# A graph network layer: edge inputs stored once and read three times, weight parts copied inside SBUF, metadata on ACT's queue, and unread products on TensorE

**Profiler page.** One profiled execution on the slowest core, in us unless ns is written; L12 is line 12 of the kernel. 1 busy time (PEld: TensorE's weight loads), 2 busy tenths in 40 slices (PEclk: granted clock), 3 DMA queues, 4 the chain that ended last, 5 costly groups with the idle time before them and its releaser, 6 DMA issues.

```text
span 546.3 us, 15688 instructions
## 1 busy us (share of the span) xinstructions
PE 497.5 (91%) x5282; PEld 376.0 (69%) x5282; DVE 389.6 (71%) x1123; ACT 342.8 (63%) x636; POOL 125.0 (23%) x196
## 2 busy tenths in 40 slices
PE   0499999999999999999999999999589999999983
PEld 0387888887878787878787888888465555556541
DVE  4577787877777777787778777777666666766653
ACT  0276666666666666666666666666266877788752
POOL 5622020202020202020202000000034544455441
PEclk9999999999999999999999999999789999999997
DMA  3726322212131313130313133130000100010001
GB/s 100 224 53 181 114 76 68 76 51 93 36 100 33 104 32 111 32 112 32 112 32 112 32 97 109 32 97 0 2 1 14 32 20 21 19 39 21 19 20 38
DMA packets 41081, 34.10 MB, mean 62 GB/s; under 512 B 3647, under 2 KB 39291, under 8 KB 41059
## 3 DMA queue, kind: packets, MB, share of 16 engines
q1 hardware_dynamic: 40203, 33.56, 20.3%
q10 hardware_dynamic: 856, 0.27, 0.2%
HBM read 19.11 MB, written 14.71 MB: 62 GB/s over the span
## 4 chain that ended last, share of the span: by engine, by line
PE 70%; DVE 10%; ACT 6%; issue 5%; POOL 4%; DMA 3%; DVEq 1%; SPq 0%; POOLq 0%
PE ps L862 33%; PE ps L882 11%; PE ps L893 7%; PE ps L867 6%; PE ps L973 4%; PE ps L853 4%; PE ps L961 3%; POOL yrstd L576 3%; ACT o_sb L492 2%; DVE u L650 2%; ACT nrm L470 2%; DVE ybn L786 2%; ACT z L463 1%; DVE bn L743 1%; DVE y L780 1%
## 5 line engine op out<-in xcount | busy, mean ns | idle before, releaser
L862 PE MATMUL ps<-w2t,h 128*128 128x128 f32 x1664 | 213.2, 282 | 0.0
L862 PEld LDWEIGHTS ps<-w2t,h 128*128 128x128 f32 x1664 | 195.6, 193 | 1.2 <-issue 0.9
L653 DVE SCALAR_TENSOR_TENSOR h<-ps,relu 128x512 f32<-128x512 f32 x208 | 133.9, 685 | 72.7 <-ACT relu L414 72.7
L414 ACT ACTIVATE relu<-ps 128x512 f32<-128x512 f32 x208 | 112.9, 595 | 103.4 <-PE ps L867 103.4
L410 ACT ACTIVATE h<-ps 128x1024 f32<-128x1024 f32 x104 | 106.0, 1020 | 3.9 <-PE ps L853 3.9
L882 PE MATMUL ps<-h,onehot 128*32 128x129 f32 x1664 | 67.6, 279 | 7.3 <-DVE accT L687 7.3
L534 POOL TENSOR_TENSOR ea_part<-ea_sb,zero_pc 128x384 bf16<-128x384 f32 x13 | 13.0, 1002 | 234.3 <-DMA ea_sb<-in_ea 234.3
L882 PEld LDWEIGHTS ps<-h,onehot 128*32 128x32 f32 x1664 | 39.9, 109 | 34.7 <-issue 34.5
L853 PE MATMUL ps<-a,w 54*128 54x512 bf16 x208 | 39.9, 380 | 14.0 <-DMA a<-parts_dram 12.9
L650 DVE SCALAR_TENSOR_TENSOR u<-z 107x512 f32<-107x512 f32 (+3 forms) x52 | 35.3, 697 | 24.3 <-ACT z L463 22.9
L893 PE MATMUL ps<-oh,d_sb 128*128 128x96 f32 x208 | 48.3, 314 | 1.6 <-DVE accT L687 1.6
(11 more groups left out here) (80 smaller groups left out, 499.6 us busy)
## 6 DMA issues: line engine op xcount, KB each, us to landing
parts_dram<-ea_part SPq DMA_DIRECT2D x39, 288.0 KB, 3.0
a<-parts_dram SPq DMA_DIRECT2D x104, 108.0 KB
out<-o_sb SPq DMA_DIRECT2D x11, 256.0 KB, 2.3
ea_sb<-in_ea SPq DMA_DIRECT2D x13, 192.0 KB, 3.4
gdst<-in_dst_g SPq DMA_DIRECT2D x1, 416.0 KB
dst_sb<-in_dst_t SPq DMA_DIRECT2D x1, 416.0 KB, 5.3
wu<-in_wu1t SPq DMA_DIRECT2D x1, 214.0 KB
base_b<-base_dram SPq DMA_DIRECT2D x1, 208.0 KB, 3.3
```

The lines of the kernel that those rows point to most:

```text
L414: act.activation(relu2[:, j % 2, g, :], ps[:, z2_bank(j, g), :], ACT.Relu, scale=1.0 - SLOPE)\
L653: return dve.scalar_tensor_tensor(out=out_, in0=z, scalar=SLOPE, in1=relu, op0=ALU.mult, op1=ALU.add)
L862: pe.matmul(ps[:, z2_bank(j, g), t * P:(t + 1) * P], h1[:, j % 2, g, t * P:(t + 1) * P], w2t[:, :], start=t == 0, stop=False, skip_group_c ...
```

**Starting point.**

| | before |
|---|---|
| median of 3 runs | 548.3 us (548.25 to 549.57) |
| profiled execution, its own time | 548.35 us |
| span of that execution | 546.3 us |
| mean granted TensorE clock | 0.984 of full speed |
| PE busy | 497.5 us (91%) |
| DVE busy | 389.6 us (71%) |
| ACT busy | 342.8 us (63%) |
| POOL busy | 125.0 us (23%) |
| DMA traffic over the span | 34.10 MB, mean 62 GB/s |

**Task.**

```python
h = _leaky(edge_attr @ Wm1.T + bm1)      # 5 -> 128
h = _leaky(h @ Wm2.T + bm2)              # 128 -> 128
msg = h @ Wm3.T + bm3
aggr = jax.ops.segment_sum(msg, dst, num_segments=x.shape[0])
cat = jnp.concatenate([x, aggr], axis=-1)
mu = jnp.mean(cat, axis=-1, keepdims=True)
var = jnp.mean((cat - mu) ** 2, axis=-1, keepdims=True)
nrm = (cat - mu) * jax.lax.rsqrt(var + 1e-05) * ln_g + ln_b
u = _leaky(nrm @ Wu1.T + bu1)            # 256 -> 214
u = _leaky(u @ Wu2.T + bu2)              # 214 -> 172
out = _layernorm(x + (u @ Wu3.T + bu3))  # 172 -> 128, all float32
```

**Patch.**

- `parts_dram` holds each of the three parts once (18 rows and not 54). One store carries all of a piece; every load reads each row three times into neighbouring partitions, and a load that took both 512-edge stretches of a chunk is now two, so that a chunk has four loads.
- The split weights are computed on 18 partitions and copied from SBUF to SBUF into `w54`, on ACT's queue and on SP's; the trip through DRAM is gone. The first-layer weights come from a second matmul against the identity, which POOL builds earlier, and not from a load.
- The metadata transfers move from SP's queue to ACT's, and `meta_row` is filled from `gm` directly. The three rows of `b2row` are loaded on SP's queue.
- ACT runs one small activation early, and TensorE runs 12 products of 128x128x128 in float32, which nobody reads, once the weight parts are ready and before it waits for `w54`.
- Counts of semaphores follow. Declarations of semaphores and the same edit of the path for unsorted targets, which these inputs do not take, are left out here.

```diff
         def sem(name):
             return ctx.enter_context(nc.semaphore(name))
-        parts_dram = nc.dram_tensor("parts_dram", [PIECES, K54, PIECE], BF16)
-        wparts_dram = nc.dram_tensor("wparts_dram", [3 * R, 2 * D], BF16)
+        parts_dram = nc.dram_tensor("parts_dram", [PIECES, 3 * R, PIECE], BF16)
         base_dram = nc.dram_tensor("base_dram", [TURNS * STRIPS], I32)
-        meta_dram = nc.dram_tensor("meta_dram", [TURNS, 2], I32)
...
         ident = sb("ident", [P, P])
         iota = sb("iota", [P, WIN])
         pidx = sb("pidx", [P, 1])
-        w1n = sb("w1n", [P, R])
-        w1t = sb("w1t", [R, D])
-        b2row = sb("b2row", [R, D])
-        wres = sb("wres", [R, 2, D])
-        wpart = sb("wpart", [R, 3, 2, D], BF16)
+        w1n = sb("w1n", [P, 3, R])
+        b2row = sb("b2row", [3 * R, D])
+        wres = sb("wres", [3 * R, 2, D])
+        wpart = sb("wpart", [3 * R, 3, 2, D], BF16)
         w54 = sb("w54", [P, 2, D], BF16)
         w2t = sb("w2t", [D, D])
         w3t = sb("w3t", [D, D])
...
             for j in range(LAG):
                 step(TURNS + j, j, lambda n, j=j: n > j)
+        def load_w54(eng, g):
+            eng.wait_ge(wsplit, 7)
+
+            eng.dma_start(w54[HALF * g:HALF * g + K54, :, :], wpart[:, :, :, :]).then_inc(w54_in, 16)
+
         def node_steps(step, first, last):
             for s in range(first, last + 1):
                 step(s, s % 2, lambda q, s=s: 0 <= s + q < SUPERS)
...
         def _(sp):
             sp.dma_start(gdst[:, :, :], dst_g.rearrange("p (a e) -> p a e", a=STRIPS)).then_inc(gdst_in, 16)
             sp.dma_start(ea_sb[:, :], ea[0]).then_inc(ea_in, 16)
+            sp.wait_ge(b2row_zero, 1)
+            for n in range(3):
+                sp.dma_start(b2row[R * n + DE:R * (n + 1), :], bm2.rearrange("(a p) -> a p", a=1)).then_inc(b2row_in, 16)
             sp.dma_start(dst_sb[:, :], dst_t).then_inc(dst_in, 16)
             def store_parts(q):
                 sp.wait_ge(parts_ready, q + 1)
-                for p in range(3):
-                    rows = parts_dram[bass.ds(q, 1), 3 * R * p:3 * R * (p + 1), :]
-                    sp.dma_start(rows.rearrange("q (rep r) n -> (q rep) (r n)", rep=3)
-                                 .rearrange("rep (x c) -> x rep c", x=P),
-                                 ea_part[:, p, :].unsqueeze(1).to_broadcast([P, 3, PC])).then_inc(parts_out, 16)
+                sp.dma_start(parts_dram[bass.ds(q, 1), :, :].rearrange("q (p r) n -> (q p) (r n)", p=3)
+                             .rearrange("p (x c) -> x p c", x=P), ea_part[:, :, :]).then_inc(parts_out, 16)
             def load_piece(q):
                 sp.dma_start(ea_sb[:, :], ea[bass.ds(q, 1), :, :].rearrange("q p c -> (q p) c")).then_inc(ea_in, 16)
-            sp.wait_ge(meta_step, 1)
-            sp.dma_start(base_dram.ap().rearrange("(p a) -> p a", a=STRIPS), rmin[:, :]).then_inc(base_out, 16)
-            sp.wait_ge(meta_step, 8)
-            sp.dma_start(meta_dram.ap(), gm[:, :]).then_inc(meta_out, 16)
-            sp.wait_ge(base_out, 16)
-            sp.dma_start(base_b[:, :], base_dram.ap().partition_broadcast(P)).then_inc(base_in, 16)
-            sp.wait_ge(meta_out, 16)
-            sp.dma_start(meta_row[:, :, :].rearrange("a i k -> a (i k)"), meta_dram.ap().rearrange("(a i) k -> a (i k)", a=1)).then_inc(meta_in, 16)
             store_parts(0)
             load_piece(1)
+            load_w54(sp, 1)
             def load_late():
                 for dst, src in [
...
                     if free:
                         sp.wait_ge(s2_done[g], (q - 1) * BODY + 2 * k + 2)
-                    sp.dma_start(a54[HALF * g:HALF * g + K54, k, :].rearrange("r (u e) -> r u e", u=2),
-                                 parts_dram[bass.ds(q, 1), :, k * 2 * TE:(k + 1) * 2 * TE]
-                                 .rearrange("q r (u g e) -> (q r) u g e", u=2, g=2)[:, :, g, :])\
-                        .then_inc(chunk_in[k], 16)
-
-            sp.wait_ge(parts_out, 48)
+                    for u in range(2):
+                        e0 = (2 * k + u) * TE + g * GE
+                        sp.dma_start(a54[HALF * g:HALF * g + K54, k, u * GE:(u + 1) * GE],
+                                     parts_dram[bass.ds(q, 1), :, e0:e0 + GE].rearrange("q r e -> (q r) e")
+                                     .unsqueeze(1).to_broadcast([3 * R, 3, GE])).then_inc(chunk_in[k], 16)
+
+            sp.wait_ge(parts_out, 16)
             for k in range(CHUNKS):
                 load_chunk(0, k, False)
...
             general = sp.value_load(flag[0:1, 0:1], min_val=0, max_val=1)
             with sp.If(general < 1):
                 def feed(q, store, load):
-                    sp.wait_ge(parts_out, 48 * (q + 1))
+                    sp.wait_ge(parts_out, 16 * (q + 1))
                     load_chunk(q, 0, True)
                     load_chunk(q, 1, True)
                     if store:
...
         @block.scalar
         def _(act):
-            act.dma_start(w1n[:, 0:DE], wm1).then_inc(weights_in, 16)
-            act.dma_start(w1n[:, DE:R], bm1.rearrange("(p a) -> p a", a=1)).then_inc(weights_in, 16)
-            act.dma_start(w1t[0:DE, :], wm1t).then_inc(weights_in, 16)
-            act.dma_start(w1t[DE:R, :], bm1.rearrange("(a p) -> a p", a=1)).then_inc(weights_in, 16)
+            act.dma_start(w1n[:, :, 0:DE], wm1.unsqueeze(1).to_broadcast([P, 3, DE])).then_inc(weights_in, 16)
+            act.dma_start(w1n[:, :, DE:R], bm1.rearrange("(p b a) -> p b a", a=1, b=1).to_broadcast([P, 3, 1]),
+                          allow_slow_non_contiguous=True).then_inc(weights_in, 16)
             act.dma_start(w2t[:, :], wm2t).then_inc(weights_in, 16)
-            act.wait_ge(b2row_zero, 1)
-            act.dma_start(b2row[DE:R, :], bm2.rearrange("(a p) -> a p", a=1)).then_inc(b2row_in, 16)
-
-            act.wait_ge(wsplit, 6)
-            act.dma_start(wparts_dram.ap().rearrange("(k r) n -> r k n", r=R),
-                          wpart[:, :, :, :].rearrange("r k h n -> r k (h n)")).then_inc(wparts_out, 16)
-            act.wait_ge(wparts_out, 16)
-            for g in range(2):
-                act.dma_start(w54[HALF * g:HALF * g + K54, :, :].rearrange("k h n -> k (h n)"),
-                              wparts_dram.ap().partition_broadcast(3)).then_inc(w54_in, 16)
+
+            act.wait_ge(meta_step, 1)
+            act.dma_start(base_dram.ap().rearrange("(p a) -> p a", a=STRIPS), rmin[:, :]).then_inc(base_out, 16)
+            act.wait_ge(meta_step, 8)
+            act.dma_start(meta_row[:, :, :], gm[:, :]).then_inc(meta_in, 16)
+            act.wait_ge(base_out, 16)
+            act.dma_start(base_b[:, :], base_dram.ap().partition_broadcast(P)).then_inc(base_in, 16)
+
+
+            act.wait_ge(consts, 1)
+            act.activation(warm[:, :], iota[:, 0:ST], ACT.Relu)
+
+            load_w54(act, 0)
             act.wait_ge(flag_ready, 1)
             general = act.value_load(flag[0:1, 0:1], min_val=0, max_val=1)
...
                       allow_small_or_imprecise_dtypes=True).then_inc(consts, 1)
             pool.iota(pidx[:, :], pattern=[[0, 1]], base=0, channel_multiplier=1,
                       allow_small_or_imprecise_dtypes=True).then_inc(consts, 1)
+            pool.memset(ident[:, :], 0.0).then_inc(pool_ident, 1)
+            pool.wait_ge(pool_ident, 1)
+            pool.affine_select(out=ident[:, :], in_=ident[:, :], compare_op=ALU.not_equal, fill=1.0,
+                               base=0, pattern=[[-1, P]], channel_multiplier=1).then_inc(pool_ident, 1)
             pool.memset(zero_pc[:, :], 0.0).then_inc(split_step, 1)
             def split_piece(q, first):
                 pool.wait_ge(split_step, 3 * q + 1)
                 pool.wait_ge(ea_in, 16 * (q + 1))
                 if not first:
-                    pool.wait_ge(parts_out, 48 * q)
+                    pool.wait_ge(parts_out, 16 * q)
                 pool.tensor_tensor(ea_part[:, 0, :], ea_sb[:, :], zero_pc[:, :], ALU.add).then_inc(split_step, 1)
                 pool.wait_ge(split_step, 3 * q + 2)
                 pool.tensor_tensor(ea_sb[:, :], ea_sb[:, :], ea_part[:, 0, :], ALU.subtract).then_inc(split_step, 1)
...
             pool.memset(h2[:, :, :, D:W], 1.0).then_inc(ones_ready, 1)
             pool.memset(half[:, :], -0.5).then_inc(consts, 1)
             pool.memset(eps[:, :], EPS).then_inc(consts, 1)
-            pool.memset(ident[:, :], 0.0).then_inc(pool_ident, 1)
-            pool.wait_ge(pool_ident, 1)
-            pool.affine_select(out=ident[:, :], in_=ident[:, :], compare_op=ALU.not_equal, fill=1.0,
-                               base=0, pattern=[[-1, P]], channel_multiplier=1).then_inc(pool_ident, 1)
-            pool.wait_ge(wsplit, 6)
+            pool.wait_ge(wsplit, 7)
             for n in range(NB):
                 pool.memset(accT[:, n * WIN:(n + 1) * WIN], 0.0).then_inc(acc_zero, 1)
             pool.memset(x_sb[:, NT - 1, :], 0.0).then_inc(x_zero, 1)
...
```

(40 more changed lines are left out.)

**Estimate beforehand.** The prediction took TensorE, busy for 91% of the span, as the limit from its first edge product on. It summed 548.3 - 3.1 (earlier first chunk) - 0.9 (faster second-layer products) = 544.3 us, between 542.2 and 546.2 us.

**Effect.** New time over old: 1.005, so close to no change.

The changed kernel takes 551.23 us (median of 9 runs, 549.57 to 553.21) against 548.32 us of the kernel before (9 runs, 546.93 to 549.57). The ratio is 1.005, with a 95% interval of 1.0031 to 1.007: it is slower by 2.9 us. The forecast was 544.3 us.

What follows compares the result with a forecast made beforehand.

Steps and rivals of the forecast that it cites:

- The prologue, up to the first edge product, is shorter by about 3.1 us: Before the first edge product: one early store brings chunk 0 at about 17.4 us, 3.1 us earlier than 20.5.
- The landing of the store: In the prologue: the store of piece 0 goes out at about 10.1 us and lands near 13.2 us.
- the 2.59 us of a load: In the prologue: transfer time added after the fourth issue, out at 14.8 us, so chunk 0 is there at about 17.4 us.
- An issue costs 0.38 us: On SP's queue: a chunk's four issues, not two, take 3.04/8 = 0.38 us each; the fourth is out at 14.8 us.
- The doubled loads arrive late: Rival, at every piece: TensorE waits 0.5 us in each of 12 pieces, costing 6 us, giving 550.3 us; slower had chance 0.03.
- Half of 1.7 us comes from unread products: First second-layer products: 12 unread products at 0.23 us each win back 0.9 us, half of the 1.7 us lost at the start.

**Why the prediction was wrong.**

The main cause: the changed kernel is slower because the loads of piece 0 occupy SP's queue for 12.7 us and not 3.0 us, as each issue of a load whose source repeats its rows takes 0.77 us. The first load of piece 1, behind them and behind ten loads of weights and vectors that nobody needs until the nodes (15.9 us of the queue), leaves at 43.62 us. TensorE came to the first product of piece 1 at 44.7 us and stood until 48.68 us. With only the order in SP's queue altered, so that the first two chunks (half the loads) of piece 1 go ahead of the late weights, the wait was gone and the kernel took 545.06 us against 551.23 us. With the parts stored three times and loaded by eight short issues for a piece as before, with the weight parts sent through DRAM again and the rest of the change kept, it was gone too (547.16 us).

**The prologue, up to the first edge product, is shorter by about 3.1 us: right.** The prediction took the store out of the line behind the metadata and found the first product at about 17.4 us; it started at 17.80 us, 2.85 us earlier than before. The landing of the store was near the estimate, 12.66 us for 13.2. The rest came near by luck: the fourth issue ended at 15.84 us, not at 14.8, but the prediction also added the 2.59 us of a load to the end of its issue, while the row counts it from the start. From its start at 15.09 us the fourth load was there within 2.7 us, and so little was lost.

**An issue costs 0.38 us: mis-sized, and this is the step that failed.** The prediction priced the four issues of a chunk at 0.38 us each, read from loads of another form, and put the effect of the doubled issues behind the first chunk at nothing in its sum. One issue in the changed kernel took 0.75 to 0.79 us. With the same number of loads and no row read three times, one took 0.28 us in the median, and the sixteen of piece 0 took 6.03 us together against 12.71 us. Doubling the number alone gave 547.72 us, close to the 547.16 us with the undoubled loads. Of the 9.7 us that the loads of piece 0 hold the queue longer, 3.0 us come with the number and 6.7 us with the form of the source. At the predicted 0.38 us the sixteen would have been out near 18.8 us (an estimate, from 12.68 us on), ahead of the parts of piece 1 at 22.01 us, and would have delayed nothing behind them.

**The doubled loads arrive late: the rival had the mechanism, and was given only 3%.** The prediction named loads that come too late at every piece as its strongest rival, at 0.5 us in each of 12 pieces and 550.3 us. That this is near the measured 551.23 us is luck: what happened was one wait of 4.0 us, at piece 1 only. In the later pieces SP has 27 us for 16 issues, 12 us of work, and TensorE waited for no load at all. The prologue is where the queue is full: between the loads of piece 0 and of piece 1 it holds a store, a piece and the ten late loads. The prediction followed the queue to the first product and never asked what the last of its new issues would push back. In the kernel before, the first load of piece 1 left at 41.07 us for a product at 46.32 us. In the changed kernel it takes 5.06 us from the first of its four issues (43.62 us) to the product (48.68 us), and the margin is eaten three times over: the first load leaves 2.55 us later, TensorE is there 1.6 us earlier, and the issues of the chunk take 3.25 us where the two of before took 1.56 us.

**The wait costs more than its length.** The granted clock of the changed kernel, in windows of a microsecond around the end of the wait (window, length, PE busy and count, and so on for the other engines, then granted clock, DMA share, GB/s):

```profile
48.00:49.00 1.00, 0.32 (x3) 0.10 (x3) 0.00 (x0) 0.00 (x0) 0.00 (x0) 1.00 0.21 70
49.00:50.00 1.00, 1.00 (x19) 0.61 (x17) 0.00 (x0) 0.00 (x0) 0.00 (x0) 0.57 0.16 55
50.00:51.00 1.00, 1.00 (x7) 0.99 (x6) 0.00 (x0) 0.23 (x2) 0.00 (x0) 0.50 0.31 86
51.00:52.00 1.00, 1.00 (x7) 1.00 (x7) 0.31 (x1) 0.97 (x2) 0.00 (x0) 0.50 0.93 302
52.00:53.00 1.00, 1.00 (x8) 1.00 (x8) 0.59 (x2) 0.00 (x0) 0.00 (x0) 0.73 0.43 92
53.00:54.00 1.00, 1.00 (x15) 0.62 (x14) 0.10 (x1) 0.11 (x1) 0.00 (x0) 1.00 0.52 186
```

The clock fell to 0.50, its lower level of 1.2 GHz, just when work came back, and was back at 1.00 from 53 us. By the chain, the strip sums behind the wait took 0.95 us and a turn later 0.58 us, the sums by node 0.67 us and 0.39 us, the second-layer products 2.80 us and 1.87 us: 1.6 us more. So a wait of 4.0 us cost 5.6 us. Taking it away by the order of the queue gave 6.2 us.

**Half of 1.7 us comes from unread products: wrong.** The prediction let 12 unread products keep the clock up, at 0.23 us each. That was the price of one record, and a float32 product shows as two: the 12 ran for 4.62 us, from 11.45 to 16.07 us, and not for 2.8 us. Nothing but two pairs of short products followed until 19.87 us. In the changed kernel the clock fell in that gap, and the second-layer products of the first turn took 3.78 us, against 3.71 us in the kernel before:

```profile
17.00:18.00 1.00, 0.20 (x2) 0.12 (x2) 0.97 (x4) 0.00 (x0) 1.00 (x4) 1.00 0.24 72
18.00:19.00 1.00, 0.20 (x2) 0.00 (x0) 0.97 (x3) 0.75 (x1) 0.92 (x2) 0.71 0.20 57
19.00:23.00 4.00, 3.67 (x16) 3.24 (x17) 1.21 (x2) 1.29 (x2) 2.85 (x3) 0.50 0.24 70
```

It came back only after 25 us, so that the second group of 16 records, at 24.55 us, was slow as well (2.37 us against 2.05 us). With the unread products taken out that group took 2.05 us; but it also did with them in and the other order in SP's queue, so the slow second group is not their doing alone:

```profile
25.07 2.05 PE L874 MATMUL ps<-w2t,h 128*128 128x128 f32 x16
```

The Trainium skill's page "TensorE: Matmul & The Clock Gate", in Part 1 on the clock gate, says that activity releases the lower clock and that idleness brings it back; the trace agrees (6 or 7 records in each microsecond from 12 to 15 us, 10 in the next, and the fall to 0.50 after the gap), and adds that here what was won was lost again before it was of use. In the two kernels that store the parts three times, unread products in, the first group took 3.35 and 3.40 us, 0.3 us less than before; in no kernel did they bring 0.9 us. Taking them away changed 551.23 us to 549.49 us in the changed kernel, and 545.06 us to 544.59 us with the other order; neither step stands clear of its intervals.

**The sum.** The changed kernel is ahead of the kernel before by 2.85 us at the first edge product, 3.05 us at the first group of second-layer products, 2.48 us at the third (the clock came back later), and 1.77 us at the last group ahead of the wait (42.35 us against 44.12; one wait of 0.64 us for DVE lies between). At the second group behind the wait it is 3.96 us late (54.91 us against 50.95): the wait and the slow products cost 5.7 us. After that the waits for DVE are 1.2 us shorter in sum than before, and the last strip sums start 2.73 us late (389.37 us against 386.64), which is the difference of the two profiled spans (549.1 us and 546.3 us). The forecast missed by 6.9 us: 5.7 us at piece 1, 0.9 us that the unread products did not bring, and 0.25 us of the start. Storing the parts once took the traffic from 34.10 MB to 26.43 MB. In the edge loop that gave nothing that shows; in the prologue, with the store tripled again and the weights sent through DRAM again, the first product came at 19.84 us and not at 17.80 us.

**What to carry to other kernels.**

When a change makes an issue dearer or adds some, follow its queue past the first transfer that you care about, to the next one that an engine waits for, and write down its slack: here 5.25 us lay between the first issue for piece 1 and its first product, and dearer issues and a faster prologue both drew on them. Loads that are needed late go behind the loads that are needed soon, whatever reads best in the source; that edit alone turned a change that lost 2.9 us into one 0.76% faster than the kernel before. Price an issue by a row of the same form, and count a float32 product as the two records that the trace shows for it. The unread products ended 3.8 us ahead of the products that they were to speed up, and nothing of the higher clock was left for these.

**What the runs showed of the hardware that was not expected.**

- Reading each row three times, by a repeated dimension in the source, makes one issue on SP's queue take 0.77 us in the median; the load of the same 54 rows without the repeat took 0.28 us, and the load before the change, with twice the bytes (108 KB against 54 KB), 0.279 us.
- Among the ten late loads one issue, of a load of 86 KB, took 5.87 us in the changed kernel and 6.32 us in the kernel before (4.81 to 6.48 us in the other runs), and two more took 2.73 and 2.55 us. It took 5.93 us with the other order in SP's queue as well; why it is so long stays open.
- TensorE's clock did not fall during the wait but behind it: it was still 1.00 in the window in which the products began again after 4.0 us (48 to 49 us), and fell towards 0.50 in the next (0.57 from 49 to 50 us).
- The granted clock of the kernel before reads 1.00 from the start, while its products from 22.99 to 26.70 us ran at about half their later speed (3.71 us for 16 against 1.98 us). In the stretch up to the first change that a trace records, the duration of a product tells more than the column. The Trainium skill, in the caveats on traces of the page "TensorE: Matmul & The Clock Gate", warns that records of the clock gate can be unreliable; here the column disagrees with the durations, though it is not shown that a record is wrong.
